# The combine stage of a mixture of experts: a buffer for every tile, products issued ahead, smaller groups

## What was changed

The row buffer `y` gets room for all 16 tiles, in the memory of the first weights of the experts, which nobody reads any more; SyncE issues up to eight loads at once, with eight semaphores. The identity products of the first eight tiles are issued before the rows are waited for, six of them before the last expert outputs are out. VectorE works in groups of two tiles (the last two tiles are groups of one), scales the older group between the statistics and the aggregates of the new one, and GpSimd computes the power -0.5 in place of square root and reciprocal. SyncE issues the stores.

```diff
-        y = sb("y", [P, 4, 2, D])
+        numbers_f = sb("numbers", [P, PICKS * SLOTS])
...
+        y = w1_sb.rearrange("p e k h -> p (e k h)").rearrange("p (t k d) -> p t k d", t=T, k=2)
...
+        y_loads = [(s, 0) for s in y_in] + [(s_gate, 16), (s_w2, 16 * KH), (s_par, 48), (s_ln, 32)]
+        GROUPS = [(t, t + 1) for t in range(0, T - 2, 2)] + [(T - 2,), (T - 1,)]
+
+        def y_loaded(eng, t):
+            s, held = y_loads[t % 8]
+            eng.wait_ge(s, held + 16 * (t // 8 + 1))
...
+                for s, held in y_loads[4:]:
+                    sp.wait_ge(s, held)
                 for t in range(T):
-                    if t >= 4:
-                        wait(sp, a_done, t - 3)
-                    sp.dma_start(y[:, t % 4], y_rows[2 * P * t:2 * P * t + 2 * P, :].rearrange("(p k) d -> p k d", k=2)
-                                 ).then_inc(y_in[t % 4], 16)
+                    if t >= 8:
+                        y_loaded(sp, t - 8)
+                    sp.dma_start(y[:, t], y_rows[2 * P * t:2 * P * t + 2 * P, :].rearrange("(p k) d -> p k d", k=2)
+                                 ).then_inc(y_loads[t % 8][0], 16)
+                for t in range(T):
+                    sp.wait_ge(o_ready, t + 1)
+                    sp.dma_start(out[t // TB, P * (t % TB):P * (t % TB) + P, :], acc[:, t, :]).then_inc(o_out, 16)
+                sp.wait_ge(o_out, 16 * T)
...
+                for n, group in enumerate(GROUPS):
+                    wait(pool, a_stats, n + 1)
+                    a, z = group[0], group[-1] + 1
+                    nc.gpsimd.tensor_tensor(rstd[:, a:z], rstd[:, a:z], half[:, :].broadcast_to([P, z - a]), ALU.pow
+                                            ).then_inc(a_std, 1)
...
+                def f_product(t):
+                    pe.matmul(pC[t % 8], ident[:, :], f[:, t, :], start=True, stop=False)
+
+                for t in range(6):
+                    f_product(t)
                 for par in range(2):
                     pe.wait_ge(y_ready[par], used_by(par))
+                    f_product(6 + par)
                 for t in range(T):
-                    wait(pe, a_used, t - 7)
-                    pe.matmul(pC[t % 8], ident[:, :], f[:, t, :], start=True, stop=False)
+                    if t >= 8:
+                        wait(pe, a_used, t - 7)
+                        f_product(t)
                     pe.wait_ge(spread_ready, t + 1)
-                    wait(pe, y_in[t % 4], 16 * (t // 4 + 1))
+                    y_loaded(pe, t)
                     for k in range(2):
-                        ins = pe.matmul(pC[t % 8], spread[:, t % 4, k, :], y[:, t % 4, k, :],
+                        ins = pe.matmul(pC[t % 8], spread[:, t % 4, k, :], y[:, t, k, :],
                                         start=False, stop=(k == 1))
                     ins.then_inc(a_done, 1)
...
-                for n in range(T // 4):
-                    for t in range(4 * n + 4, min(4 * n + 8, T)):
-                        spread_weights(t)
-                    act.wait_ge(a_stats, n + 1)
-                    nc.scalar.activation(rstd[:, 4 * n:4 * n + 4], rstd[:, 4 * n:4 * n + 4], ACT.Sqrt).then_inc(a_std, 1)
-                    if n:
-                        for t in range(4 * n - 4, 4 * n):
-                            store(t)
...
+                for n, group in enumerate(GROUPS):
+                    older = GROUPS[n - 1] if n else ()
+                    a, z = group[0], group[-1] + 1
+                    for t in group:
                         wait(dve, a_done, t + 1)
                         own.did(nc.vector.bn_stats(stats[:, t, :], pC[t % 8]))
+                    for t in older:
+                        scaled(t)
                     own.wait()
-                    for t in range(4 * n, 4 * n + 4):
+                    for t in group:
                         own.did(nc.vector.bn_aggr(mv[:, t, :], stats[:, t, :]))
                     own.wait()
-                    nc.vector.tensor_scalar(rstd[:, 4 * n:4 * n + 4], mv[:, 4 * n:4 * n + 4, 1], LN_EPS, None, ALU.add
-                                            ).then_inc(a_stats, 1)
...
+                    nc.vector.tensor_scalar(rstd[:, a:z], mv[:, a:z, 1], LN_EPS, None, ALU.add).then_inc(a_stats, 1)
+                    if older:
+                        wait(dve, a_std, n)
+                    for t in older:
+                        added(t)
+                for t in GROUPS[-1]:
+                    scaled(t)
+                wait(dve, a_std, len(GROUPS))
+                for t in GROUPS[-1]:
+                    added(t)
```

More of the change, by code:

```diff
@@ L1770, in experts @@
         ys = sb("ys", [P, 2, D])
-        y = sb("y", [P, 4, 2, D])
+        numbers_f = sb("numbers", [P, PICKS * SLOTS])
         spread = sb("spread", [P, 4, 2, P])
         acc = fT[:, :, :].rearrange("p k n -> p (k n)").rearrange("p (t d) -> p t d", t=T)
-        acc_2d, y_2d = fT[:, :, :].rearrange("p k n -> p (k n)"), y[:, :, :, :].rearrange("p a k d -> p (a k d)")
+        acc_2d = fT[:, :, :].rearrange("p k n -> p (k n)")
         at_lane = acc_2d[:, 0:PICKS * P // 2].bitcast(BF16).rearrange("p (n l) -> p n l", n=PICKS)
         at_tile = acc_2d[:, PICKS * P // 2:PICKS * P // 2 + PICKS * SLOTS].rearrange("p (n s) -> p n s", n=PICKS)
-        numbers = y_2d[:, 0:PICKS * SLOTS].bitcast(BF16).rearrange("p (n s) -> p n s", n=PICKS)
+        numbers = numbers_f[:, :].bitcast(BF16).rearrange("p (n s) -> p n s", n=PICKS)
+        y = w1_sb.rearrange("p e k h -> p (e k h)").rearrange("p (t k d) -> p t k d", t=T, k=2)
         pX = [ps("pX0", [P, 512]), ps("pX1", [P, 512])]
@@ L2091, in spread_weights @@
                     ins.then_inc(spread_ready, 1)
[L2093 to L2097, removed]
+                for t in range(T):
                     spread_weights(t)
-                for n in range(T // 4):
-                    for t in range(4 * n + 4, min(4 * n + 8, T)):
-                        spread_weights(t)
-                    act.wait_ge(a_stats, n + 1)
-                    nc.scalar.activation(rstd[:, 4 * n:4 * n + 4], rstd[:, 4 * n:4 * n + 4], ACT.Sqrt).then_inc(a_std, 1)
-                    if n:
-                        for t in range(4 * n - 4, 4 * n):
-                            store(t)
-                for t in range(T - 4, T):
-                    store(t)
-                act.wait_ge(o_out, 16 * T)
             @block.vector
@@ L2304, in _, with scaled, added @@
                 own = Chain(dve, s_dve, before + OWN_TILE * USED)
-                def statistics(n):
-                    for t in range(4 * n, 4 * n + 4):
+                def scaled(t):
+                    nc.vector.scalar_tensor_tensor(acc[:, t, :], pC[t % 8], mv[:, t, 0:1], lng[:, :],
+                                                   ALU.subtract, ALU.mult).then_inc(a_used, 1)
+                def added(t):
+                    wait(dve, a_used, t + 1)
+                    nc.vector.scalar_tensor_tensor(acc[:, t, :], acc[:, t, :], rstd[:, t:t + 1], xr[:, t, :],
+                                                   ALU.mult, ALU.add).then_inc(o_ready, 1)
```

## The computation

```python
out = jnp.einsum('ted,te->td', y, combine)
out = _ln(out + xf, ln_g, ln_b)
...
x = x + _L0_ffn_ref(...)
```

## Where the time went without the edit

| | |
|---|---|
| median of 3 runs | 1338.6 us (1337.72 to 1340.4) |
| profiled execution | 1336.14 us, span 1334.4 us |
| granted TensorE clock, mean | 0.968 |
| TensorE (PE) busy | 1205.2 us, 90% |
| VectorE (DVE) busy | 977.9 us, 73% |
| ScalarE (ACT) busy | 625.8 us, 47% |
| GpSimd (POOL) busy | 315.0 us, 24% |

### Its profile

One profiled execution on the slowest core, in us unless ns is written; L12 is line 12 of the kernel. 1 busy time (PEld: TensorE's weight loads), 2 busy tenths in 40 slices (PEclk: granted clock), 3 DMA queues, 4 the chain that ended last, 5 costly groups with the idle time before them and its releaser, 6 DMA issues. The chain is left out here.

```text
span 1334.4 us, 19467 instructions
## 1 busy us (share of the span) xinstructions
PE 1205.2 (90%) x6678; PEld 733.6 (55%) x6679; DVE 977.9 (73%) x1756; ACT 625.8 (47%) x1172; POOL 315.0 (24%) x260
## 2 busy tenths in 40 slices
PE   6699999999999999879999999999999734999976
PEld 4477777877787778633333343334333322666654
DVE  3788868877887787677788768877887266677746
ACT  4333333333333333227677767766778521444432
POOL 1422245223422222112101200120000013566640
PEclk9899999999999999989999999999999966999999
DMA  7000024000400000014800750262220070111125
GB/s 258 6 1 1 1 64 84 1 1 1 74 1 1 0 1 1 1 54 76 165 2 7 134 103 0 52 122 48 88 102 1 0 230 20 56 62 64 61 81 158
DMA packets 61744, 72.86 MB, mean 55 GB/s; under 512 B 14320, under 2 KB 53232, under 8 KB 61024
## 3 DMA queue, kind: packets, MB, share of 16 engines
q1 hardware_dynamic: 53456, 57.23, 18.5%
q0 software_dynamic: 3792, 10.36, 2.5%
q10 hardware_dynamic: 4416, 4.20, 0.9%
HBM read 52.73 MB, written 18.78 MB: 54 GB/s over the span
## 5 line engine op out<-in xcount | busy, mean ns | idle before, releaser
L1486 ACT ACTIVATE pt<-pR 128x512 f32<-128x512 f32 x512 | 287.9, 600 | 102.2 <-PE pR L1373 96.0
L1581 DVE TENSOR_REDUCE neg_max<-pS 128x1 f32<-128x1024 f32 x240 | 288.0, 1220 | 63.7 <-PE pS L1351 62.1
L1373 PE MATMUL pR<-qs,ks 100*128 100x512 bf16 x512 | 187.9, 386 | 3.8 <-DVE qs L1556 2.4
L1351 PE MATMUL pS<-ks,qs 100*128 100x512 bf16 x480 | 144.9, 384 | 8.0 <-DVE neg_max L1581 6.4
L1385 PE MATMUL b_pO<-pt,b_v 128*32 128x512 f32 x1024 | 138.0, 611 | 2.3 <-ACT pt L1486 1.8
L1373 PEld LDWEIGHTS pR<-qs,ks 100*128 100x128 bf16 x512 | 49.3, 98 | 150.0 <-ACT pt L1486 44.8
L382 PE MATMUL pP<-w_feat,a_xT 128*128 128x512 f32 x256 | 122.6, 603 | 2.0 <-ACT a_xT L620 1.2
L268 POOL TENSOR_TENSOR kf<-kf,fsum 128x2048 f32<-128x2048 f32 x16 | 57.9, 3621 | 219.8 <-DVE fsum L772 219.8
L268 POOL TENSOR_TENSOR qs<-qs,fsum 128x2048 f32<-128x2048 f32 x16 | 58.8, 3673 | 150.6 <-DVE fsum L772 150.6
L440 PE MATMUL pO<-v,am 128*128 128x96 f32 x512 | 91.2, 275 | 0.0
L639 ACT COPY qfT<-pT 128x512 f32<-128x512 f32 x64 | 37.0, 579 | 108.9 <-PE pT L408 108.9
(11 more groups left out here) (318 smaller groups left out, 2190.7 us busy)
## 6 DMA issues: line engine op xcount, KB each, us to landing
ks<-k_scr SPq DMA_DIRECT2D x8, 768.0 KB
qs<-q_scr SPq DMA_DIRECT2D x24, 256.0 KB
k_scr<-parts SPq DMA_DIRECT2D x18, 256.0 KB, 2.7
ks<-k_scr SPq DMA_DIRECT2D x8, 512.0 KB
ks<-in_L_ffn_w_dram SPq DMA_DIRECT2D x2, 2048.0 KB, 11.5
ks<-in_L_ffn_w_dram SPq DMA_DIRECT2D x4, 1024.0 KB, 11.1
c_y<-y_rows SPq DMA_DIRECT2D x16, 256.0 KB, 3.0
cx<-in_ctx_dram SPq DMA_DIRECT2D x3, 768.0 KB, 12.3
```

The costliest lines, as they stand in the source:

```text
L1351: ins = pe.matmul(pS1[:, slot, 512 * half:512 * half + 512], qs[0:KR, bass.ds(par, 1), h, P * t:P * t + P].rearrange("r a n -> r (a n)"), ...
L1373: pe.matmul(ring[bank], ks[0:KR, bass.ds(par, 1), h, P * j:P * j + P].rearrange("r a n -> r (a n)"), qs[0:KR, bass.ds(par, 1), h, :].rearr ...
L1486: nc.scalar.activation(pt[:, j % 2, i, :], ring[bank], ACT.Exp).then_inc(exp_done, 1)
L1581: nc.vector.tensor_reduce(neg_max[:, hg % 2, u // G, u % G:u % G + 1], pS1[:, u % 2, :], AX_X, ALU.max, negate=True).then_inc(max_done, 1)
```

## Timing with the edit

New time over old: 0.9968, so close to no change.

| | before | after |
|---|---|---|
| median | 1340.04 us (1336.14 to 1343.48, 17 runs) | 1335.96 us (1331.66 to 1339.07, 17 runs) |
| span of the profiled execution | 1334.4 us | 1334.8 us |
| first row load issued to the end | 39.0 us | 32.8 us |

The ratio is 0.9968, with a 95% interval of 0.9957 to 0.9979: 2.8 to 5.8 us faster. The two profiled spans say nothing on that. The one of before (execution of 1336.14 us) was the fastest of its 17, the one of after (1336.51 us) a middling one, and its experts' block opened 7.6 us later (at 1074.1 against 1066.5 us), behind code that the change doesn't touch. So the stage has to be measured from an event of its own: the issue of the first row load, at 1295.38 before and 1301.92 after.

A forecast was written before the change was run, and what follows sets the result against it. VectorE was taken to bound the last stage from the second pair on: tiles 0 to 3 by 1304.4, then 21.1 plus 0.3 and the store's 2.5 us. Predicted 1332.0 us (1338.6 less 6.6), range 1329.6 to 1334.4.

The forecast's parts named there:

- VectorE becomes the bound after the second pair: Last 41 us: with products ahead TensorE needs 0.87 us a tile, so VectorE bounds from the second pair on.
- VectorE's price of 1.41 us a tile: Last stage, per tile: statistics 0.38, aggregate 0.10, scale 0.39, add 0.41, small operations and waits 0.13 us (estimate).
- the last tile's wait for its power: End of the stage: the 0.56 us power has a group's time except at the last tile, put at 0.3 us.
- The clock low at the first tiles: First row tiles: TensorE's clock at 0.51 despite idling 2.6 us instead of 4.6; tiles 0 to 3 measured by about 1304.4.
- The last store needs 2.5 us more: End of the span: after VectorE's work on the last group, the last store adds 2.5 us.
- The sum: Last stage: tiles 0 to 3 by 1304.4, VectorE 21.1 plus 0.3, store 2.5; span ends at 1328.3, 6.1 us sooner.
- The range: Whole kernel: 1329.6 to 1334.4 us around 1332.0; chances faster 0.90, same 0.06, slower 0.04.
- between the two clocks: Whole kernel: 6.6 us gain, between 6.1 us with the clock low at first and 8.4 us at the full clock.
- The way to slower: Last stage: gaps keep TensorE's clock low throughout, 8 tiles at 1.7 us and 8 at 2.55, 1341.6 us; slower chance 0.04.

The follow-up runs named there:

- second pair of profiles: Both kernels profiled again with nothing edited: changed kernel 1331.66 us, ratio 0.9941 to before; kernel before, timed once, 1335.77 us.
- the three other kernels with products ahead: Changed kernel with root back on ScalarE (1331.11 us), that plus one idle GpSimd memset (1335.24 us), and changed kernel with groups of four (1335.69 us).

## Afterwards

### Why the prediction missed by a little, and why its sum came out

The main cause of the gain: once the first four tiles are measured, VectorE no longer waits for TensorE, and those four come sooner. From the issue of the first row load to the last addition it was 36.6 us before and 26.6 us after (37.0 and 28.0 in a second pair of profiles). The main cause of the gain's smallness: GpSimd's drain at the end of the block, which takes back about 4 us of these 10. It was hidden before and stands alone at the end after.

- **VectorE becomes the bound after the second pair, since the products ahead leave TensorE 0.87 us a tile: right that it does, but not for that reason alone.** It is busy 17.22 of the 17.46 us between the statistics of tile 3 and those of tile 15. With the identity products put back into the loop alone, that stretch is the same 17.46 us, and the last addition comes 30.4 us after the first load instead of 26.6: the 3.8 us are lost before tile 3 (2.4 us against the profile of the changed kernel in which the clock fell). With groups of four in place of two alone, it comes after 30.5 us, and 3.4 of the 3.9 us are lost after tile 3. Behind tile 3 the change gained 6.8 us (26.3 to 19.5); the half of it that the small groups don't explain lies with the other parts (row buffers, products ahead together with the groups, the power) and wasn't taken apart.
- **VectorE's price of 1.41 us a tile: too high.** It is 1.30 us: 2.60 from pair to pair. The 0.13 us a tile put on small operations and waits were an estimate, and they are 0.05; statistics and aggregate are 0.06 cheaper than the forecast's 0.48, the addition 0.03 dearer than its 0.41. For the last tile's wait for its power 0.3 us had been put; it is 0.1. With it, VectorE needs 19.5 us after tile 3's statistics where 21.4 had been forecast.
- **The clock low at the first tiles: a wrong assumption in four executions of five.** With eight products ahead TensorE stands 2.5 to 2.6 us before the rows instead of 4.6. In the first profile of the changed kernel the clock then stayed full, and tile 3 was measured 7.1 us after the first load's issue; it stayed full in the three other kernels with products ahead too, where tile 3 took 7.6 to 7.7 us. In the second profile of the changed kernel it fell to 0.50 once the products had begun, the stretch averaged 0.70, and it was 8.5 us. The forecast had 9.0. Both profiles of before and the run without products ahead show 0.50 or 0.51 there. The Trainium skill, page "TensorE: Matmul & The Clock Gate", Part 1, says that the gate goes by how busy the array has recently been, and that its observation isn't tied to the kernel's start. The traces agree as far as that the same code and nearly the same pause can end at either level: full after 2.57 us, fallen after 2.50.
- **"The last store needs 2.5 us more": the step that failed.** The end of the span came 6.2 us after the last addition, 3.7 us more. The last store had landed by 1330.3, 1.7 us after its issue, so the store was sized if anything a little high; what the sum left out is GpSimd's drain of 7.33 us, which now starts with the last power, 1.3 us before the last addition's end. The kernel with the root back on ScalarE alone had a tail of 2.1 us and 1331.1 us in all; with one idle 0.10 us memset on GpSimd added to that, the tail was 5.4 us and the time 1335.2 us. The profile of before held the number: GpSimd's DRAIN of 7405 ns at 1293.0, and nothing after it to wait for it. The forecast counted the power at its 0.56 us alone and the drain at nothing.
- **The sum.** Forecast 9.0 + 21.4 + 2.5 = 32.9 us for the stage; measured 7.1 + 19.5 + 6.2 = 32.8, and 8.5 + 19.5 + 6.2 = 34.2 in the second profile. The start and VectorE's work were 1.9 us too long each, the end 3.7 us too short: errors of opposite sign cancelled, and that the stage came out right was luck. Without the drain's overhang of about 4.2 us (1330.4 to 1334.6) it would, as an estimate, have been 28.6 and 30 us.
- **The range was too narrow, and its base too low.** The measured 1335.96 us lie above 1334.4. The forecast took 6.6 us off 1338.6, the median of three runs; with 17 runs the kernel before has 1340.04, and 6.6 off that is 1333.4. The stage's own gain, 6.2 and 5.2 us in the two pairs of profiles, is close to the forecast one, while the median's gain was 4.1 us in the first comparison and 8.4 in the second (intervals 2.8 to 5.8 and 5.2 to 10.6). Single executions of either kernel spread over 7 to 10 us. Most of that arises ahead of the stage: in unchanged code the experts' block opens anywhere within 7.6 us, and nearly all of that is there at the end of the kernel's first block (584.3 to 592.3 us), where TensorE's clock between 541 and 560 us was 1.00 in some executions and 0.82 in the others. Why the clock falls in one execution and not in another, and what the first comparison's 4.1 us owe to it, stays open. The half microsecond added for "between the two clocks" was small beside it.
- **The way to slower, a clock that stays low throughout, did not come about.** Between tile 3's and tile 15's statistics the clock was full with TensorE busy 13.58 of 17.46 us.

### What to carry to other kernels

In these traces the last instruction on an engine sets when its drain starts, and the block is left only when all engines have drained. Before work is moved to an engine that had long finished, read its DRAIN at the line of the block and add it to the new end of its work: here a helper of 0.75 us had a drain of 7.33 us, and an idle memset of 0.10 us one of 6.65. In this kernel GpSimd is best left out of the last seven microseconds, though the power on it saved VectorE some 1.7 us. For a loop over banks like this one, small groups gained twice: banks came free one pair after another, so that VectorE was idle 0.2 us between tile 3's and tile 15's statistics and not 3.7, and 2.06 us of work were left after the last statistics and not 6.78. And where the change acts on a few per cent of a kernel, measure the stage from an event of its own: here the totals of two profiles (1334.4 and 1334.8 us) hid a gain of 6.2 us.

### What the runs showed of the hardware

- GpSimd's drain at the end of this block took 7.41, 7.33, 6.65 and 7.41 us, in the kernels whose last operation there was a scatter, a power of 0.75 us, a memset of 0.10 us and a scatter. After a power on four elements (1.18 us) it took 7.76. Less the operation that runs within it, some 6.6 us are left for both powers and the memset. At the ends of the two earlier blocks of the kernel before the same engine's drain took 3.73 and 1.29 us; why it differs between blocks wasn't tried. The Trainium skill, page "VectorE: DVE Perf Modes", section "The DRAIN you can't avoid", tells of DRAINs from a kernel's preamble and postamble of about 12 ns, constant on all five engines. The DRAINs at the line of this block are others and not constant: in the changed kernel SyncE's took 7 ns, VectorE's 499, ScalarE's 722, TensorE's 4075 and GpSimd's 7332.
- GpSimd's power in the combine stage took 0.75 us for one element per partition, 0.87 for two and 1.18 for four. Inside the experts' steps one element took 0.56 us; why less wasn't tried.
- With the identity products in the loop and the clock at 0.50, up to eight loads in flight carried 337 GB/s from the first product with rows on; four in flight had carried 188 GB/s in the kernel before, at 0.51.
